# Attention and FFN over 16 images: row maxima computed 12 steps ahead in place of 13, and turned behind the closing step

## What was changed

LEAD goes from 13 to 12, so each tile of maxima is made and read one step closer to the scores that need it. A half unit is then closed at steps 4 and 12 of a unit, in place of 3 and 11. The transpose is called in the step that closes, behind its four maxima, and no longer behind those of the step that follows; so it stays at the end of steps 4 and 12. The side jobs and the program order of GpSimd stay as they were.

```diff
-LEAD = 13
+LEAD = 12
...
                         if closes and k == 1:
                             close_half(half_unit - 1)
                 elif closes:
                     close_half(half_unit - 1)
-                if step % NK == 1 and has_unit((half_unit - 1) // NT):
+                if closes:
                     turn_half(half_unit - 1)
```

## What the kernel has to compute

```python
# x: (16, 128, 32, 32) f32; 8 heads of 16 channels, L = 1024 pixels
hid = group_norm(x, 32 groups)
qkv = einsum('oc,bcl->bol', qkv_w, hid) + qkv_b
weight = softmax(einsum('bhct,bhcs->bhts', q * scale, k * scale))
a = einsum('bhts,bhcs->bhct', weight, v)
x = x + proj_w @ a + proj_b
h = gelu(rmsnorm2d(x)); x = x + conv_w @ h + conv_b
h = gelu(ffn_w1 @ rmsnorm2d(x) + ffn_b1); x = x + ffn_w2 @ h + ffn_b2
```

## The kernel as it stood

| | |
|---|---|
| median of 3 runs | 1646.09 us (1644.2 to 1646.28) |
| profiled execution: time, span | 1645.59 us, 1643.5 us |
| granted TensorE clock, mean | 0.983 |
| PE, DVE, ACT, POOL busy, share of the span | 97%, 87%, 82%, 20% |
| the same from 100 to 1300 us (attention), us of 1200 | PE 1196.5, DVE 1170.1, ACT 1074.1, POOL 230.1 |
| DVE row maxima (L1131), 2048 of them | 1256.5 us busy, 681 ns each |

### Its profile

The page is one execution under the profiler, slowest core; times in us unless marked ns, Lnnn a source line. Parts: engine busy times, 40 slices in busy tenths (PEclk is TensorE's granted clock), DMA queues, the critical chain, the costliest instruction groups (busy, mean ns, idle before and its releaser), DMA issues.

```text
span 1643.5 us, 29687 instructions
## 1 busy us (share of the span) xinstructions
PE 1596.9 (97%) x10602; PEld 673.5 (41%) x10602; DVE 1437.9 (87%) x2414; ACT 1341.3 (82%) x2479; POOL 335.1 (20%) x411
## 2 busy tenths in 40 slices
PE   4999999999999999999999999999999999899999
PEld 2433333333333333333333333333434333455555
DVE  4999999999999999999999999999999993455552
ACT  1388888989888989888888888888898887576664
POOL 3102121212121212121112111212111131322220
PEclk8799999999999999999999999999999998999999
DMA  6133333333333333333333333333333320234331
GB/s 120 30 48 60 61 60 61 60 60 60 60 60 61 60 61 59 61 60 60 61 60 60 61 60 61 47 60 48 61 47 61 47 63 29 88 112 117 103 100 69
DMA packets 58610, 105.91 MB, mean 64 GB/s; under 512 B 32864, under 2 KB 33632, under 8 KB 58464
## 3 DMA queue, kind: packets, MB, share of 16 engines
q1 hardware_dynamic: 55968, 95.11, 33.7%
q10 hardware_dynamic: 2496, 8.91, 1.5%
HBM read 34.48 MB, written 9.05 MB: 26 GB/s over the span
## 4 chain that ended last, share of the span: by engine, by line
PE 91%; DVE 4%; SPq 2%; DMA 1%; issue 1%; ACT 0%; POOL 0%; ACTq 0%; DVEq 0%; POOLq 0%
PE psum L749 30%; PE psum L733 20%; PE psum L715 17%; PE psum L862 7%; PE psum L639 4%; DVE maxes L1131 3%; PE psum L833 2%; PE psum L834 2%; PE psum L835 2%; PE psum L631 2%; PE psum L676 2%; SPq L371 1%; PE psum L870 1%; DMA q_stack<-rows 1%; DMA k_stack<-k_low 1%
## 5 line engine op out<-in xcount | busy, mean ns | idle before, releaser
L1131 DVE TENSOR_REDUCE maxes<-psum 128x1 f32<-128x512 f32 x2048 | 1256.5, 681 | 43.9 <-PE psum L715 38.0
L1019 ACT ACTIVATE probs<-psum 128x512 f32<-128x512 f32 x2048 | 1076.1, 598 | 153.3 <-PE psum L733 139.6
L715 PE MATMUL psum<-k_stack,q_stack 62*128 62x512 f32 x2048 | 698.0, 441 | 8.0 <-DMA k_stack<-k_low 5.7
L733 PE MATMUL psum<-q_stack,k_stack 64*128 64x512 f32 x2048 | 686.1, 436 | 3.0 <-DMA q_stack<-rows 1.7
L749 PE MATMUL psum<-probs,values 128*32 128x512 f32 (+1 forms) x5120 | 573.2, 520 | 0.0
L733 PEld LDWEIGHTS psum<-q_stack,k_stack 64*128 64x128 f32 x2048 | 330.6, 186 | 312.3 <-ACT probs L1019 270.8
L715 PEld LDWEIGHTS psum<-k_stack,q_stack 62*128 62x128 f32 x2048 | 336.7, 187 | 264.3 <-DVE maxes L1131 233.4
L749 PEld LDWEIGHTS psum<-probs,values 128*32 128x32 f32 x5120 | 101.0, 108 | 194.3 <-issue 189.2
L493 POOL CAST parts<-neg_max 128x16 fp32r<-128x16 f32 x64 | 12.7, 198 | 548.7 <-DVE neg_max L1110 548.7
L862 PE MATMUL psum<-probs,first_weights 128*128 128x512 f32 x256 | 116.6, 598 | 0.9 <-DVE raw L1299 0.9
L1029 ACT ACTIVATE probs<-psum,params_sb 128x512 f32<-128x512 f32 x128 | 82.2, 686 | 20.9 <-PE psum L835 14.8
(11 more groups left out here) (95 smaller groups left out, 965.5 us busy)
## 6 DMA issues: line engine op xcount, KB each, us to landing
q_stack<-q_high SPq DMA_DIRECT2D x128, 128.0 KB, 4.0
k_stack<-k_high SPq DMA_DIRECT2D x128, 128.0 KB, 5.2
values<-inv_rms_rows SPq DMA_DIRECT2D x32, 512.0 KB, 4.9
x_sb<-in_x SPq DMA_DIRECT2D x16, 512.0 KB, 7.6
q_stack<-rows SPq DMA_DIRECT2D x512, 2.0 KB
attn<-raw SPq DMA_DIRECT2D x128, 64.0 KB, 2.3
inv_den<-inv_den_rows SPq DMA_DIRECT2D x128, 64.0 KB, 2.2
out<-raw ACTq DMA_DIRECT2D x16, 512.0 KB, 6.7
```

Source lines behind the costliest of these rows:

```text
L715: nc.tensor.matmul(bank_of(max_place[tile]), q_stack[used, place, p, chunk % 4, chunk // 4, :], k_stack[used, place, p, HALF * key_half:HA ...
L733: nc.tensor.matmul(psum[:, tile % BANKS, :], k_stack[used, place, p, 128 * chunk:128 * chunk + 128], q_stack[used, place, p, :, t, :], sta ...
L1019: nc.scalar.activation(probs[:, tile % PROBS, :], psum[:, tile % BANKS, :], ACT.Exp, scale=SCALE).then_inc(probs_ready, 1)
L1131: nc.vector.tensor_reduce(maxes[:, chunk // 4, j, 4 * p + chunk % 4, key_half:key_half + 1], bank_of(max_place[max_tile(u, s, k)]), axis=A ...
```

## A guess before measuring

The prediction took VectorE, busy 1170.1 of 1200 us in the attention stage with TensorE hardly behind, as the bound. It added 2.2 us for each of 15 images, 33 us, and nothing for the end: 1679 us, in 1667 to 1691.

## Measured

New time over old: 1.0306, so slower.

The changed kernel takes 1693.88 us (median of 6 runs), against 1645.14 us for the kernel before (6 runs): ratio 1.0306, 95% interval [1.0296, 1.0316]. That is 48.7 us slower, 2.9 us beyond the top of the predicted range.

A forecast was written before the change was run, and what follows sets the result against it.

The forecast's parts named there:

- the direction: Whole kernel: slower, at chance 0.94, against faster 0.03 and same 0.03.
- the stall: Projection in step 13: TensorE waits some 2.4 us more for GpSimd's multiplication; 2.2 us taken, times 15: 33 us.
- little to catch up with: Attention stage: VectorE busy 1170.1 of 1200 us, TensorE hardly behind, so a stall starving both is paid in full.
- the sum: Whole kernel: 33 us for 15 projection waits, nothing booked at the attention's end, giving 1679 us.
- The transpose and the row copies: Attention: transpose stays at 594.60 us, its parts ready at 594.1, so no wait; row copies keep their time.
- The two ends of the attention: Start saves one step of maxima, 2.4 us; VectorE's chain to the first convolution starts unchanged; nothing booked.
- The strongest way to the other side: TensorE has real slack, VectorE's ring hides the rest, start's step saved: 1644 us; faster 0.03, same 0.03.

## Looking back

### Why the direction and the stall were right, and the size too small

**The main cause.** VectorE closes a half unit (it reduces the last maxima), and GpSimd, in program order, first makes the high and low parts of that result and only then multiplies the attention output of the image before by its inverse denominators; TensorE projects that output in step 13. With the lead one step shorter the half unit is closed at step 12 in place of 11, so the multiplication comes 2.4 us later against the steps (first image: 182.08 in place of 179.67 us, with the first exponential at 68.99 in place of 68.96). The projection had no slack: TensorE stands 2.28 us in each of 15 images, 34.2 us in all; before, only its weight loads waited for the multiplication, 7.2 us in all, beside running products. With just the multiplication moved ahead of the parts, and both edits of the change kept, the kernel took 1645.1 us in place of 1693.9, against 1644.3 before (ratio 1.0006, interval 0.9994 to 1.0018). So the shorter lead and the turn behind the closing cost nothing measurable by themselves, once the multiplication is out of their way. (With the turn behind the closing but the lead left at 13, the transpose comes a step earlier, and the kernel took 1649.4 us, 5.1 us above before. With the lead at 12 the transpose keeps its old place.)

**The stall, forecast at 2.2 us for each image times 15, 33 us: right.** Where the clock stayed at full speed, an image took 84.55 us in place of 82.39, 2.2 us more. With the gap in TensorE filled by useless products but its wait kept, an image took some 84.6 us, and the kernel 1680.4 us, 36.1 us above before; one half-clock stretch, of 6.8 us, is in that. With the stall cut to 1.23 us, by a multiplication in two halves of which the projection needs the first only, the kernel took 1661.9 us, 17.6 us above. So a stall here costs about its own length: VectorE is busy 1170 of 1200 us in the attention stage, TensorE by its modelled ends even 1196, and VectorE has just two tiles to read meanwhile. The forecast that there would be little to catch up with held.

**The step that failed: the sum had no term for TensorE's clock.** The forecast took the stall's own length as the whole price and put the work behind it at the durations of the kernel before, where the granted clock was 1.00 from 100 to 1300 us. In the profiled execution of the changed kernel 8 of the 15 stalls are followed by a stretch at half clock, seven of 3.4 us and one of 6.8 us. In one of them the projection's two pieces took 2.07 us in place of 1.13, and VectorE stood 3.27 us in place of 2.03. An image with a stretch of 3.4 us took 86.18 us, 1.6 us more than one without; the image with 6.8 us took 2.9 us more. Together that is some 14 us, and the forecast of 1679 us was 14.9 us short. Filling the gap removed the stretches in the 14 images where it was filled and gave back 13.4 us (1693.9 to 1680.4; 12.6 us against each one's own runs of the kernel before). The times of single executions fit: of the six of the changed kernel, five had a mean granted clock of 0.973 to 0.975 and took 1692.8 to 1695.5 us, the sixth had 0.968 and took 1702.4 us. The predicted range, to 1691 us, left no room for this, although the profile before showed the lower clock at hand, in a stretch where TensorE stood 4.4 us in all (granted clock 0.85; columns: stretch, its length, busy us of PE, PEld, DVE, ACT, POOL with instructions, granted clock, DMA share, GB/s):

```profile
1340.00:1385.00 45.00, 40.58 (x232) 15.17 (x224) 26.25 (x33) 35.56 (x62) 12.39 (x9) 0.85 0.08 20
```

The Trainium skill, "TensorE: Matmul & The Clock Gate", section "What's actually happening" in Part 1, says that "the default state is throttled, and activity releases the throttle"; by that rule, the trace agrees: 0.51 in the stretch behind a stall, 1.00 again after it, and 1.00 throughout the attention stage once the gap was filled. The same page, section "HAM oscillation — how this bites in real kernels", describes a kernel that falls back to the low clock at each of its waits for DMA, which are longer; here the trace shows it behind 8 of 15.

**The transpose and the row copies: right.** The forecast was that the transpose keeps its place and finds its parts ready, and that the copies of its rows keep their time. Transposes followed the closing without a wait except for the last (0.6 us, as before), and the weight loads of the score products waited 16.9 us in all for the row copies, in place of 22.7.

**The two ends of the attention, booked at nothing: about right as a sum, but neither half of the reason holds.** The forecast had the shorter lead save 2.4 us of maxima at the start, and VectorE's chain to the first convolution start when it did. At the start nothing was saved: the first scores wait for row copies, these come behind the first transpose, and that starts at 61.56 us in place of 61.51. VectorE's chain at the end starts at 1399.52 us in place of 1349.85, which is 49.7 us later, 1.9 us more than the span grew (47.8 us). The span lost 45.1 us from the first multiplication to the fifteenth; the remaining 2.7 us are one more stall of 2.2 us and some 0.5 us for both ends.

**The strongest way to the other side, that TensorE catches up after each stall and the ring of tiles hides the rest from VectorE, fell:** VectorE's idle time before the maxima rose from 43.9 to 92.5 us.

### What to carry to other kernels

When a change moves an event by a step, look for everything that stands behind it in program order on the same engine, related or not, and for the consumer of each. Here a wait of 0.48 us that was already there said that the full shift would be paid. Price a new TensorE stall twice: its own length where the other engine is full (2.2 us for 2.28 us here), and the work behind it at half clock in a part of the cases (1.6 us more in 7 of 15 here, 2.9 us in one). In this kernel both went away when the delayed multiplication, which doesn't need the parts, was issued ahead of them.

### What was not expected of the hardware

A gap of 2.26 to 2.30 us in TensorE's work was followed by half clock behind 8 of 15 stalls, in one profiled execution. A gap of 1.23 us was followed by it behind none of 15, and the same wait with 1.98 us of it filled behind none of the 14 that were filled. Why 8 and not the other 7 isn't shown by these runs.
